# Fixed order places for every stage of a Mamba block, with lent PSUM banks for two more turns

## The diff under test

All positions of the lists that were found by the helper for the shared bank are now written out, and `put_at` takes the place of both helpers. Of the four `z` stages of the first batch, `z 1` is made in the opening, in a bank of `dbu_two`, where 13 filler transposes stood; `z 2` and `z 3` both use `work_ps`, and no stage of this batch borrows bank 4 around unit 2. The second batch's x-hat moves from ACT to POOL, in the opening. The turns of y (`yt`, all but the last) borrow bank 4 and those of dt\*u (`du`, all but that of each batch's first chunk and one more) bank 5, around unit 8 of a pass. The products dt\*u of chunks 1 to 3 are made one a pass instead of one after another. Places of `in`, `z`, `xp`, `dt`, `o`, the silu episodes and the last sums are shifted.

```diff
                 put(pos + pace * step, "pe", kind, j, b, step)
-        waiting = []
-        def put_shared(pos, kind, j, b, lag, reader="act", pace=0.8):
-            waiting.append((pos, len(waiting), kind, j, b, lag, reader, pace))
...
-        def put_borrowed(pos, kind, j, b, lag, bank, pace=0.8):
-            q, unit = int(pos // PASS), pos % PASS
-            s = 1 if bank < 4 else 2 if unit < 8 else 4
-            borrowed[kind, j, b] = (bank, q * PASS + (12 if s == 1 else 2 if s == 2 else 8))
-            lent.setdefault((q + 1 if s == 1 else q, s), []).append((kind, j, b))
-            put_stage(pos, kind, j, b, pace)
-            put(pos + lag, "act", kind, j, b)
+        def put_at(kind, j, b, steps, read, reader="act", bank=None):
+            if bank is not None:
+                q, unit = int(steps[0] // PASS), steps[0] % PASS
+                s = 1 if bank < 4 else 2 if unit < 8 else 4
+                borrowed[kind, j, b] = (bank, q * PASS + (12 if s == 1 else 2 if s == 2 else 8))
+                lent.setdefault((q + 1 if s == 1 else q, s), []).append((kind, j, b))
+            for step, pos in enumerate(steps):
+                put(pos, "pe", kind, j, b, step)
+            put(read, reader, kind, j, b)
+            if kind == "in":
+                for delay in range(1, TAPS):
+                    put(read + 0.7 * delay - 0.4, "dve", "tap", j, b, delay)
+            elif kind == "o":
+                put(read + 0.5, "sp", "o", j, b)
+            elif kind == "xp":
+                put(read + 0.1, "sp", "xp", j, b)
         def first_prologue():
             put(-99, "act", "exp_table")
...
-            put(-87.05, "pe", "warm", 4)
-            put(-86.9, "pe", "warm", 9)
             put(-84.2, "pe", "warm", 2)
             put_stage(-88, "z", 0, 0, 0.1)
             put(-89.41, "act", "z", 0, 0)
+            put_stage(-87.05, "z", 1, 0, 0.1)
+            put(-85.8, "act", "z", 1, 0)
...
                 put((-83.9, -83.7)[s] if s < 2 else 2 * (s - 2) - 0.3, "dve", "diag", s, 0)
             for c in range(1, C):
                 put(5.5 + 2 * c, "pool", "dtu", c, 0)
-                put_shared(PASS * c - 6.7, "du", c, 0, 1.2)
-            put_shared(1.1, "z", 1, 0, 1.9)
-            put_borrowed(2.1, "z", 2, 0, 2.3, 4)
-            put_shared(3.5, "z", 3, 0, 1.9)
+                if c == 1:
+                    put_at("du", c, 0, [9.3], 10.5)
+                else:
+                    put_at("du", c, 0, [PASS * c - 7.1], PASS * c - 5.9, bank=5)
+            put_at("z", 2, 0, [1.1, 1.9], 3.2)
+            put_at("z", 3, 0, [4.4, 5.2], 7.1)
         def prologue(front, b):
             first = b == 1
...
                 put(-86.6, "dve", "stats", 0, b)
                 put(-86.55, "dve", "mean", 0, b)
                 put(-85, "pool", "rstd", 0, b)
-                put(-64, "act", "xh", 0, b)
+                put(-84.9, "pool", "xh", 0, b)
             else:
                 for k in range(KT):
-                    put(front - 15 + 2 * k + 0.5, "dve", "stats", k, b)
-                put(front - 7.5, "dve", "mean", 0, b)
-                put(front - 7, "pool", "rstd", 0, b)
-                put(front - 2.5, "act", "xh", 0, b)
+                    put(front - 18 + 2 * k + 0.5, "dve", "stats", k, b)
+                put(front - 10.5, "dve", "mean", 0, b)
+                put(front - 10, "pool", "rstd", 0, b)
+                put(front - 6.5, "act", "xh", 0, b)
             for i in range(DC):
-                put_borrowed(front + (8.1 if first else 2.1) + 0.6 * i, "xt", i, b, 1.5, 4 + i)
+                pos = front + (8.1 if first else -3.8) + 0.6 * i
+                put_at("xt", i, b, [pos], pos + 1.5, bank=(4 if first else 2) + i)
             if b + 1 < BATCHES:
-                put(front + (9.5 if first else 3.5), "sp", "load_x", b + 1)
+                put(front + (9.5 if first else -2), "sp", "load_x", b + 1)
+            def at_front(kind, j, steps, read, bank=None):
+                put_at(kind, j, b, [front + pos for pos in steps], front + read, bank=bank)
+            if first:
+                in_at = (10.6, 11.6), (16.6, 18.4), (22.9, 25.6), (31, 32.6)
+            else:
+                in_at = (2.3, 3.3), (9.6, 10.7), (18.3, 19.3), (25.6, 26.7)
             for c in range(C):
-                put_shared(front + (9.9 if first else 4.6) + 4.4 * c, "in", c, b, 2.1, pace=0.9)
-            late = front + (35.1 if first else 30.1)
-            put_shared(late, "xp", 0, b, 4.4, pace=1)
-            put_shared(late + 6, "bct", 0, b, 1.2)
-            put(late + 7.4, "sp", "scatter", 0, b)
-            for c in range(C):
-                if first:
-                    pos, bank = front + (44.1, 50.1)[c // 2], (2, 4)[c // 2] + c % 2
-                else:
-                    pos, bank = front + (40.1, 44.1)[c // 2], (4, 2)[c // 2] + c % 2
-                put_borrowed(pos, "dt", c, b, 1.6 + c % 2, bank)
-            soft = front + (53.2 if first else 47.6)
+                at_front("in", c, in_at[c], in_at[c][1] + 1.2)
+            if first:
+                at_front("z", 0, (12.2, 13.2), 14.8, 2)
+                at_front("z", 1, (28.2, 29.2), 30.8, 2)
+                at_front("z", 2, (46.4, 47.4), 48.8)
+            else:
+                at_front("z", 0, (12.2, 13), 14.4, 2)
+                at_front("z", 1, (14.4, 15.2), 16.3, 3)
+                at_front("z", 2, (28.2, 29.2), 30.8, 2)
+            if first:
+                at_front("xp", 0, (38.4, 39.5, 41, 42), 43.2)
+            else:
+                at_front("xp", 0, (37.2, 38.6, 39.6, 41), 42.2)
+            at_front("bct", 0, (44.4,), 45.6)
+            put(front + 46, "sp", "scatter", 0, b)
+            at_front("dt", 0, (44.9,), 46.5, 2)
+            at_front("dt", 1, (44.9,), 47.5, 3)
+            if first:
+                at_front("z", 3, (51.3, 52.3), 53.3)
+            else:
+                at_front("z", 3, (46.4, 47.4), 48.8)
+            at_front("dt", 2, (50.3,), 51.9, 4)
+            at_front("dt", 3, (50.3,), 52.9, 5)
+            soft = front + 53.4
             put(soft, "act", "softplus_table")
             put(soft + 0.1, "act", "softplus", 0, b)
             put(soft + 0.2, "act", "exp_table")
-            for c in range(C):
-                put(soft + 2 + 1.7 * c, "pool", "dtu", c, b)
-                put_shared(soft + 4 + 1.7 * c, "du", c, b, 1.2)
-            put_borrowed(front + 12.1, "z", 0, b, 2.6, 2, pace=1)
-            put_borrowed(front + 28.1, "z", 1, b, 2.6, 2, pace=1)
-            put_shared(front + (43.1 if first else 47.1), "z", 2, b, 2.6, pace=1)
-            put_borrowed(front + 60.1, "z", 3, b, 2.6, 2, pace=1)
+            put(soft + 2, "pool", "dtu", 0, b)
+            at_front("du", 0, (59.4,), 60.4)
+            for c in range(1, C):
+                put(front + U + PASS * c - 11, "pool", "dtu", c, b)
+                at_front("du", c, (U + PASS * c - 7.1,), U + PASS * c - 5.9, 5)
             for s in range(SETS):
                 put(front + (48, 48.1, 50, 52, 55, 57)[s], "sp", "diag", s, b)
         def silu_at(b):
-            return b * U + (15 if b == 0 else 13 if b + 1 < BATCHES else 12)
+            return b * U + (15 if b == 0 else 16.6 if b + 1 < BATCHES else 12)
         def silu(b):
             pos = silu_at(b) + 0.02
...
             put(pos + 0.1, "act", "silu_z", 0, b)
             put(pos + 0.2, "act", "exp_table")
             if b + 1 < BATCHES:
-                pos = b * U + (31.5 if b == 0 else 26)
+                pos = b * U + (35.5 if b == 0 else 31.2)
                 put(pos, "act", "silu_table")
                 put(pos + 0.3, "act", "silu_u", 0, b + 1)
                 put(pos + 0.4, "act", "exp_table")
         def epilogue(front, b):
+            if b + 2 < BATCHES:
+                steps = (31, 32.8, 34.3, 35.3), (51.3, 52.3, 54.9, 57.4)
+            else:
+                steps = (10, 11.1, 12.9, 14.9), (31, 32.8, 34.3, 35.3)
             for i in range(DC):
-                put_shared(front + (25.5, 42.1)[i], "o", i, b, 4.8, "dve", pace=1.1)
+                put_at("o", i, b, [front + pos for pos in steps[i]], front + steps[i][-1] + 1.3, "dve")
         first_prologue()
         for b in range(BATCHES):
...
         for b in range(BATCHES):
             for c in range(C):
                 q = b * C + c
-                put(q * PASS - (8 if b > 0 else 3) if q > 0 else -4, "act", "skip", c, b)
+                put(q * PASS - 2.5 if q > 0 else -4, "act", "skip", c, b)
                 put(q * PASS + SUM_LAG + (3.25 if q > 0 else 1), "pe", "y_start", b, c)
                 for j in range(J):
                     g = group_no(b, c, j)
-                    put(2 * g + 2 + SUM_LAG + (1.3 if j == 0 else 0), "pe", "sum", b, c, j)
+                    lag = SUM_LAG + (1.3 if j == 0 else 0) if q < BATCHES * C - 1 or j < 2 else 3.1
+                    put(2 * g + 2 + lag, "pe", "sum", b, c, j)
                     put(2 * g + 2, "pool" if g < G - 1 else "dve", "prod", b, c, j)
```

(35 more changed lines are left out.)

## The program it belongs to

```python
shift, scale, gate = jnp.split(jnp.einsum('bc,ec->be', jax.nn.silu(c), ada_w) + ada_b, 3, axis=1)
xn = _layernorm(x, ln_g, ln_b) * (1.0 + scale[:, None, :]) + shift[:, None, :]
x_in, z = jnp.split(jnp.einsum('bsd,ed->bse', xn, in_proj_w), 2, axis=-1)
u = silu(causal depthwise conv of x_in, 4 taps, + conv_b)
dt_r, B, C = jnp.split(jnp.einsum('bsd,ed->bse', u, x_proj_w), [64, 80], axis=-1)
dt = jax.nn.softplus(jnp.einsum('bsr,dr->bsd', dt_r, dt_proj_w) + dt_proj_b)
def step(h, inp):                       # h: 4 x 512 x 16, A = -exp(A_log)
    dt_t, B_t, C_t, u_t = inp
    h = h * jnp.exp(dt_t[:, :, None] * A) + (dt_t * u_t)[:, :, None] * B_t[:, None, :]
    return h, jnp.einsum('bdn,bn->bd', h, C_t)
y = (ys + u * D_param) * silu(z)
out = x + gate[:, None, :] * jnp.einsum('bsd,ed->bse', y, out_proj_w)
```

## Baseline

| | before |
|---|---|
| time, median of 3 runs | 440.67 us (438.86 to 440.91) |
| the profiled execution's own time | 440.3 us |
| its span | 438.2 us |
| PE busy | 391.3 us (89%) |
| DVE busy | 354.3 us (81%) |
| POOL busy | 323.9 us (74%) |
| ACT busy | 305.3 us (70%) |
| scans (DVE, L1011) | 256 of 1.20 us, busy 297.4 us |
| products (POOL, L589) | 127 of 2.376 us, busy 298.3 us |
| first scan starts | 35.67 us |

### One profiled run, no edit

The page is one execution under the profiler, slowest core; times in us unless marked ns, Lnnn a source line. Parts: engine busy times, 40 slices in busy tenths (PEclk is TensorE's granted clock), DMA queues, the critical chain, the costliest instruction groups (busy, mean ns, idle before and its releaser), DMA issues.

```text
span 438.2 us, 9081 instructions
## 1 busy us (share of the span) xinstructions
PE 391.3 (89%) x3652; PEld 282.4 (64%) x3652; DVE 354.3 (81%) x385; ACT 305.3 (70%) x437; POOL 323.9 (74%) x165
## 2 busy tenths in 40 slices
PE   8997598789998989799997999889998988989895
PEld 5543375557676766566676875666767777677773
DVE  3469287889788798978878799887878899898992
ACT  3458878468789769597695869587787779656520
POOL 2014395668879988667779988686969999999880
PEclk9999899899999999999998999999999999999999
DMA  8509510000145420000137510000118710000201
GB/s 275 193 3 327 202 50 0 1 0 2 8 145 193 168 75 1 1 1 27 4 122 238 194 50 2 1 1 24 8 32 258 257 57 1 1 25 1 73 1 48
DMA packets 25768, 33.70 MB, mean 77 GB/s; under 512 B 12800, under 2 KB 15616, under 8 KB 25728
## 3 DMA queue, kind: packets, MB, share of 16 engines
q1 hardware_dynamic: 25728, 33.13, 23.6%
HBM read 29.22 MB, written 3.90 MB: 76 GB/s over the span
## 4 chain that ended last, share of the span: by engine, by line
PE 31%; DVE 9%; POOL 9%; issue 8%; ACT 5%; POOLq 0%; DVEq 0%
PE y_ps L769 11%; POOL prod L589 7%; DVE h L1011 7%; PE work_ps L706 5%; PE dbu_two L757 4%; PE dbu_four L757 4%; POOL dtu L491 2%; ACT d_a L906 2%; PE work_ps L675 2%; DVE u L968 1%; PE dbu_four L670 1%; PE work_ps L666 1%; PE work_ps L701 1%; ACT sz L824 1%; DVE sz L1027 1%
## 5 line engine op out<-in xcount | busy, mean ns | idle before, releaser
L589 POOL TENSOR_TENSOR prod<-h,c_rep 128x1024 f32<-128x1024 f32 x127 | 298.3, 2376 | 73.6 <-DVE h L1011 72.6
L906 ACT ACTIVATE d_a<-dt,a_neg 128x512 f32<-128x512 f32 x256 | 177.3, 721 | 60.1 <-DVE h L1011 59.7
L1011 DVE TENSOR_TENSOR_SCAN h<-d_a,dbu_four 128x512 f32<-128x512 f32 x160 | 184.7, 1200 | 16.5 <-PE dbu_four L757 13.4
L769 PE MATMUL y_ps<-ident,prod 128*128 128x128 f32 x1024 | 136.5, 278 | 0.0
L1011 DVE TENSOR_TENSOR_SCAN h<-d_a,dbu_two 128x512 f32<-128x512 f32 x96 | 112.7, 1202 | 24.5 <-PE dbu_two L757 21.6
L769 PEld LDWEIGHTS y_ps<-ident,prod 128*128 128x128 f32 x1024 | 115.0, 142 | 26.7 <-issue 17.8
L757 PEld LDWEIGHTS dbu_two<-diag,dtu_rows 64*128 64x128 f32 x768 | 47.7, 190 | 26.4 <-issue 21.3
L757 PEld LDWEIGHTS dbu_four<-diag,dtu_rows 32*128 32x128 f32 (+1 forms) x1280 | 47.0, 186 | 27.1 <-issue 16.5
L757 PE MATMUL dbu_two<-diag,dtu_rows 64*128 64x128 f32 x768 | 56.8, 288 | 6.5 <-ACT sz L860 3.4
L757 PE MATMUL dbu_four<-diag,dtu_rows 32*128 32x128 f32 (+1 forms) x1280 | 56.1, 283 | 5.6 <-DVE h L1011 5.6
L666 PE MATMUL work_ps<-xn,w_x 128*128 128x512 f32 x48 | 25.4, 635 | 9.5 <-DVE u L968 7.3
(11 more groups left out here) (129 smaller groups left out, 318.6 us busy)
## 6 DMA issues: line engine op xcount, KB each, us to landing
c_rep<-c_dram SPq DMA_DIRECT2D x32, 512.0 KB, 4.8
diag<-diag_dram SPq DMA_DIRECT2D x24, 128.0 KB, 3.8
x_sb<-in_x_rows SPq DMA_DIRECT2D x4, 512.0 KB, 3.6
xt_sb<-in_x_cols SPq DMA_DIRECT2D x4, 512.0 KB, 4.2
out_cols<-xt_sb SPq DMA_DIRECT2D x8, 256.0 KB, 2.1
diag<-in_ada_w SPq DMA_DIRECT2D x3, 512.0 KB, 6.6
diag<-diag_dram SPq DMA_DIRECT2D x24, 64.0 KB, 2.4
diag_dram<-diag SPq DMA_DIRECT2D x8, 128.0 KB, 6.5
```

What stands on the lines that cost most here:

```text
L589: nc.gpsimd.tensor_tensor(prod[:, g % RP].rearrange("p n t -> p (n t)"), h[:, g % RH].rearrange("p n t -> p (n t)"), c_rep[:, j, :], ALU.m ...
L769: op = nc.tensor.matmul(y_ps[:, k * P:(k + 1) * P], lhsT=prod[:, g % RP, n, k * P:(k + 1) * P], rhs=ident[:], is_transpose=True, start=Fal ...
L906: nc.scalar.activation(d_a[:, i % RA, :], dt[:, q % RT, :], ACT.Exp, scale=a_neg[:, a_col:a_col + 1]).then_inc(da_ready, 1)
L1011: nc.vector.tensor_tensor_scan(h[:, g % RH, n, :], d_a[:, i % RA, :], dbu, 0.0, ALU.mult, ALU.add).then_inc(scan_done, 1)
```

## A guess before measuring

The prediction took DVE's wait for `dbu` to limit the first pass and nearly full engines, POOL at 23.76 of 24 us, the later batches. It summed 440.67 - 8.0 + 0.6 - 3.0 = 430.3 us, range 425.0 to 437.0.

## Measured

Run time went up by 2.5%.

The changed kernel takes 450.66 us (median of 4 runs, 450.31 to 452.73), beside 440.62 us for the kernel before: a ratio of 1.0246 with a 95% interval of 1.0205 to 1.0287. It is slower by 10 us.

What follows compares the result with a forecast made beforehand.

Steps and rivals of the forecast that it cites:

- The first pass gives back 8.0 us: First pass, after the sixth scan: DVE's 8.55 us wait for `dbu` shrinks to about 0.5 us, giving back 8.0 us.
- 0.6 us for the opening: Opening, between x-projection and first dt: ACT makes an extra copy of z, adding 0.6 us.
- 1.0 us for each of the three steady batches, 3.0 us: Later batches: spread dt*u products and ACT reads outside episodes, less new loans, net 1.0 us each, 3.0 us in all.
- The strongest way to end slower: PE waits 1.2 us for late dt*u in nine passes, first pass gives little: about 445 us; slower overall 0.05.

## Looking back

### Why the prediction was wrong

The prediction was 430.3 us (425.0 to 437.0) against 440.67 us before, faster at 88%. The kernel took 450.66 us, slower by 2.5%.

**The main cause was not in the sum.** The change also moves the three convolution taps of each chunk of the next batch 0.6 unit forward in VectorE's list, to 0.3 unit behind ScalarE's copy of `u` (`read + 0.7 * delay - 0.4`). With this one expression put back to the old distance (`+ 0.2`) and everything else kept, the changed kernel took 437.86 us beside 439.20 us for the kernel before. So the places of the taps made the whole slowdown: 12.8 us between the two kernels, or 11.4 us when each is set against the kernel before that was timed beside it (+10.0 us beside 440.62 us, -1.3 us beside 439.20 us). In the changed kernel VectorE stood 23.1 us at taps, waiting for ScalarE; 9.5 us in the kernel before; 15.6 us with the taps put back. An engine that works through a fixed list holds every scan behind the tap, ready or not. The Trainium skill, page "PSUM — Partial Sum Buffer", section "Engine vs sequencer instructions", states that the queues of ScalarE, VectorE and GpSimdE are strict FIFO; the trace agrees: at 155.10 us a tap starts after 2.17 us of waiting, and a scan only after it; with the taps put back that scan ran ahead of the tap, which then waited 1.06 us.

**The wait spread to TensorE, and its clock with it.** TensorE waited for scans behind the taps, was busy for 2.59 of 6 us, and its granted clock fell to 0.50 (1.2 GHz) from 158 to 164 us; sixteen sums took 3.62 us there, and 1.91 us at the same place with the taps put back. At this place the changed kernel lost 3.56 us against that one: 1.11 us by VectorE's longer wait at the tap, and 2.45 us by its longer wait for `dbu` behind the slow sums. The mean granted clock was 0.988 in the kernel before, 0.951 in three of four runs of the changed one and 0.968 with the taps put back. The Trainium skill, page "TensorE: Matmul & The Clock Gate", section "HAM oscillation — how this bites in real kernels", describes such falls to half rate in a kernel whose TensorE waits for DMA between bursts of matmuls; this trace agrees on the fall, with waits for a scan and for the closing product of only 2.00 and 1.54 us.

How the 12.8 us divide between the waits and the clock is not measured, but two runs bound it. The same move of the taps made on the kernel before, whose clock hardly moved (0.988 in the profiled executions of both), cost 3.0 us (442.71 against 439.68 us). And the changed kernel with the closing product 0.2 unit earlier took 442.53 us in one execution at a mean clock of 0.969 and 450.95 us in another at 0.946, so one and the same program was 8.4 us longer where its clock was lower. An estimate from these: at 0.969 it was 4.7 us slower than the kernel with the taps put back (437.86 us at 0.968), so some 3 to 5 us are the waits themselves and some 8 us the clock that fell behind them. Waits can also make a kernel slow with little loss of clock: with the turns of y and dt\*u in the shared bank and the taps put back it took 451.58 us at 0.981.

**"The first pass gives back 8.0 us", less 0.6 us for the opening: right in its mechanism, wrong in size.** The wait of 8.55 us vanished as forecast. The opening alone, on the kernel before, gave 4.0 us (435.24 against 439.20 us), not 7.4. In its first pass a new wait of 2.08 us follows, and a later one grows from 2.17 to 3.22 us: the next stages, which had lain in the shadow of the long wait, now end last. The 0.6 us put down for the extra copy cannot be checked, since the start of the first scan varies from 35.30 to 36.89 us between kernels with the same opening.

**"1.0 us for each of the three steady batches, 3.0 us": this is the step that failed.** It came from more room on GpSimd, less what the loans take back. The term stood for all that the change does behind the opening, and it had nothing in it for the taps, which cost the 12.8 us above. What is left of the change without them is the changed kernel with the taps put back, against the opening alone: fixed places, loans, dt\*u one a pass.

It took 437.86 against 435.24 us on the same chip, so by the medians it costs 2.6 us instead of giving 3.0; the executions overlap (435.55 to 438.48 and 434.92 to 437.34 us), so its sign is less sure than that the 3.0 us did not come. In the profiled executions, between the closing products of passes 3, 7, 11 and 15, it and the kernel before took 99.6 and 100.8, 97.5 and 97.3, 79.5 and 76.9 us: one batch gives the 1.0 us of the forecast, the next gives none, the last loses 2.6. VectorE's waits for `dbu` in the first of these batches are 7.7 us, as good as the 7.8 us before, and its wait at taps is 4.2 us instead of 1.4; in the changed kernel these were 11.5 and 6.4 us, although GpSimd had got some room (22.55 instead of 23.76 of 24 us busy at the same place).

I took room on the fullest engine for time at the end, and judged the moved places by what they were near, not by which instruction would stand at the head of which list. The account is -4.0 us for the opening, +2.6 us for the rest, and +11.4 us for the taps (12.8 us less the 1.4 us between the two timings of the kernel before): the measured +10.0 us, to which these differences add up by their making.

**The strongest way to end slower was the wrong one.** I named TensorE waiting for dt\*u from POOL. No such wait is left in the changed kernel; there were 4.3 us of them before. Nine waits of 1.2 us with little back from the first pass would also give 451 us, not the 445 I wrote; that this lies by the measured 450.66 us is chance, as none of these waits came. I also expected the loans to cost something. Undone, they left the kernel slower still (461.42 us), though that run also had to move some turns, so it shows that the places in the shared bank are worse, not what a loan costs.

### What to carry to other kernels

Where an engine works through a fixed list, look in a diff for every consumer that moves closer to its producer, even by half a unit, and ask what stands behind it that could have run: here 0.6 unit for 36 small instructions cost some 12 us of 450, most of it by way of another engine's clock by the estimate above. Count a removed wait only up to the next thing that would have ended in its shadow: of 8.55 us, 4.0 were left. A small wait on VectorE can become TensorE's idle time and then its clock, so read the granted clock of short stretches before trusting a sum of waits.

### What the runs showed of the hardware

TensorE's clock fell with no wait longer than 2.00 us just before: it was busy for 1.13, 0.87 and 0.59 of three stretches of 2 us, with waits of 2.00 and 1.54 us, and granted 1.00, 0.97 and 0.50. With the taps later it waited once, for 2.13 us, was busy for 0.09 of one 2 us stretch and for 1.78 and 2.00 us of those around it, and kept 1.00.

One program took quite different times, and its clock differed with them: the changed kernel with the closing product 0.2 unit earlier took 442.53 us at a mean of 0.969 and 450.95 us at 0.946. X-hat of one batch (four instructions of 128x256) took 5.22 us on GpSimd and 2.08 us on ScalarE. On GpSimd it ran from 30.56 us, before the first scan at 36.89 us, so it held up no product of the scans.
